# A mask through extra contraction rows, and matmuls that take turns between bands of the array

**Profiler page.** The page is one execution under the profiler, slowest core; times in us unless marked ns, Lnnn a source line. Parts: engine busy times, 40 slices in busy tenths (PEclk is TensorE's granted clock), DMA queues, the critical chain, the costliest instruction groups (busy, mean ns, idle before and its releaser), DMA issues. The chain is left out here.

```text
span 2026.0 us, 54933 instructions
## 1 busy us (share of the span) xinstructions
PE 1625.5 (80%) x20878; PEld 1283.6 (63%) x20879; DVE 1258.9 (62%) x3872; ACT 766.4 (38%) x1402; POOL 443.5 (22%) x455
## 2 busy tenths in 40 slices
PE   6999966434899992687888887878888499999998
PEld 4787743224898891576777777777777345555554
DVE  4665656563566663576777676877776555555554
ACT  3445421112333330344444443444443244444443
POOL 1000107777100003332333332333310000000000
PEclk9999975556999996798998898999889699999999
DMA  1111122123522225554555454554540100000000
GB/s 42 32 31 33 39 84 81 51 66 93 74 70 68 69 61 106 100 102 86 98 95 101 94 104 87 101 95 94 100 83 13 30 0 11 14 12 10 10 10 16
DMA packets 126822, 124.89 MB, mean 62 GB/s; under 512 B 14324, under 2 KB 97268, under 8 KB 126536
## 3 DMA queue, kind: packets, MB, share of 16 engines
q1 hardware_dynamic: 108968, 99.06, 23.0%
q0 software_dynamic: 9248, 19.25, 4.3%
q10 hardware_dynamic: 8448, 4.20, 0.7%
HBM read 79.25 MB, written 43.19 MB: 60 GB/s over the span
## 5 line engine op out<-in xcount | busy, mean ns | idle before, releaser
L2038 PE MATMUL d_bank<-d_prod,d_w_f 128*128 128x512 f32 x320 | 174.0, 626 | 10.2 <-DVE d_prod L1947 9.2
L1432 DVE TENSOR_TENSOR c_att<-c_bank,c_pos 32x64 f32<-32x64 f32 x512 | 128.0, 250 | 50.4 <-ACT c_pos L1288 22.8
L1818 ACT ACTIVATE d_hid<-d_bank 128x512 f32<-128x512 f32 x160 | 95.0, 594 | 146.7 <-PE d_bank L2031 127.5
L1609 PE MATMUL c_bank<-c_prob,k_posv 128*32 128x32 f32 x4096 | 130.7, 196 | 24.0 <-issue 24.0
L1950 DVE TENSOR_TENSOR d_prod<-d_hid,d_bank 128x512 f32<-128x512 f32 x128 | 87.5, 685 | 96.2 <-ACT d_hid L1818 96.2
L1609 PEld LDWEIGHTS c_bank<-c_prob,k_posv 128*32 128x32 f32 x4096 | 127.7, 113 | 26.2 <-issue 25.1
L977 PE MATMUL e_bank<-w_w,e_hT 128*128 x1152 | 142.8, 278 | 0.2 <-DVE e_hT L934 0.2
L934 DVE TENSOR_SCALAR e_hT<-e_bank,w_b 128x256 f32<-128x256 f32 x288 | 119.3, 477 | 34.6 <-PE e_bank L48 34.6
L46 PE MATMUL d_bank<-d_xT_h,d_w_h 128*128 128x512 f32 x192 | 140.3, 731 | 0.0
L1541 PEld LDWEIGHTS c_bank<-c_q_ops,c_k_ops 96*128 96x128 bf16 x4096 | 126.8, 99 | 20.9 <-issue 10.1
L977 PEld LDWEIGHTS e_bank<-w_w,e_hT 128*128 128x128 f32 x1152 | 137.6, 195 | 0.4 <-issue 0.4
(11 more groups left out here) (361 smaller groups left out, 3826.2 us busy)
## 6 DMA issues: line engine op xcount, KB each, us to landing
c_k_ops<-c_k_parts SPq DMA_DIRECT2D x96, 256.0 KB
c_q_ops<-c_q_parts SPq DMA_DIRECT2D x96, 128.0 KB, 3.5
e_xs<-x_slots SPq DMA_DIRECT2D x72, 128.0 KB, 2.1
y_slots<-e_y SPq DMA_DIRECT2D x72, 128.0 KB, 1.9
c_k_parts<-c_k_p SPq DMA_DIRECT2D x16, 512.0 KB
a_ctx_f<-in_ctxT SPq DMA_DIRECT2D x16, 256.0 KB, 2.8
x<-in_x SPq DMA_DIRECT2D x16, 256.0 KB, 3.0
w_w<-in_w SPq DMA_DIRECT2D x16, 256.0 KB, 5.7
```

Source lines behind the costliest of these rows:

```text
L1432: ins = dve.tensor_tensor(att[k * SQ:(k + 1) * SQ, bs, t], out[:, k // 2, :, t], pos[u * SQ:(u + 1) * SQ, :, k, bs].rearrange("p t b -> p ...
L1609: ins = pe.matmul(out, posv[:, at:at + 2 * DP], prob[:, i::2, :, t, :], start=t % QT == 0 and i == 0, stop=i == 1, skip_group_check=True)
L1818: act.activation(hid[:, u % 2, :], ps_h[u % 2][:], ACT.Tanh if u < SC else ACT.Gelu, scale=0.5 if u < SC else 1.0).then_inc(m["hid_ready"], 1)
L2038: pe.matmul(ps_out[par][:], w_f[:, at:at + D], prod[:, b, :], start=u == 0, stop=u == UNITS - 1).then_inc(m["prod_free"], 1)
```

**Timings so far.**

- median of 3 runs: 2024.29 us (2019.19 to 2027.74)
- the profiled execution: 2027.76 us, span 2026.0 us
- mean granted TensorE clock: 0.889 of full
- TensorE busy, matmul: 1625.5 us (80%)
- VectorE busy: 1258.9 us (62%)
- ScalarE busy: 766.4 us (38%)
- GpSimd busy: 443.5 us (22%)
- third stage, 1200 to 1400 us of the span: TensorE / VectorE / ScalarE busy: 164.1 / 147.0 / 87.0 us of 200
- same stretch: granted clock, mean busy share of the DMA engines: 0.91, 0.51

**Computes.**

```python
A = jnp.einsum('bhtd,bhsd->bhts', q, k)
Brel = jnp.einsum('bhtd,tsd->bhts', q, pos_k)
scores = (A + Brel) / math.sqrt(DK)
m = mask[:, None, :, :] == 0
scores = jnp.where(m, neg, scores)
attn = jax.nn.softmax(scores, axis=-1)
attn = jnp.where(m, 0.0, attn)
x = jnp.einsum('bhts,bhsd->bhtd', attn, v)
x = x + jnp.einsum('bhts,tsd->bhtd', attn, pos_v)
```

**Change tried.** The mask's matmul goes. The stationary operand of the position products gets four more rows (one per batch of the group), the moving operand four rows of ones and zeros that pick the batch, loaded once. The four rows of a bank's mask are refilled per group by a DMA from ScalarE's queue, out of a scratch in DRAM, into which SyncE stores each supertile's mask. The mask is loaded in another layout. In three loops the order of matmuls is changed so that neighbours write different bands of output partitions.

```diff
 # phase_a, output product
-                        for b in range(2):
-                            for c in range(NC):
+                        for c in range(NC):
+                            for b in range(2):
...
+KM = KT + QB
...
-        self.posk = sb("posk", [KT, S, 2, S], BF16)
+        self.posk = sb("posk", [KM, S, 2, S], BF16)
...
 # SyncE
-                    sp.dma_start(mask_i[:], g.d["maskT"][:, bass.ds(n * W, W)]).then_inc(m["mask_loaded"], 16)
+                    sp.dma_start(mask_i[:], g.d["mask"][bass.ds(n * P, P), :]).then_inc(m["mask_loaded"], 16)
+                def store_mask(n, par):
+                    sp.wait_ge(m["mask_ready"], n + 1)
+                    sp.dma_start(mask_scratch[par].rearrange("h b q n -> (h b q n)").rearrange("(p n) -> p n", p=P),
+                                 mask[:].rearrange("p t h s -> p (t h s)")).then_inc(m["mask_stored"], 16)
...
                 load_inputs(0, 0)
+                store_mask(0, 0)
                 spread(0, 0)
...
                     sp.wait_ge(m["v_done"], s + 1)
-                    sp.wait_ge(m["mask_ready"], s + 1)
                     load_inputs(s + 1, 1 - par)
+                    store_mask(s + 1, 1 - par)
                     spread(s + 1, 1 - par)
...
 # GpSimd, once
+                pool.dma_start(q_ops[KT:KM, :, :, :, :, :].rearrange("k a h b t c -> k (a h b t c)"), g.d["batch_rows"]
+                               ).then_inc(m["batch_rows"], 16)
...
 # ScalarE
+                def mask_rows(n, par, i):
+                    act.wait_ge(m["mask_stored"], 16 * n + 16)
+                    act.dma_start(posk[KT:KM, i % (S // QT) * QT:(i % (S // QT) + 1) * QT, :, :].rearrange("k t h s -> k (t h s)"),
+                                  mask_scratch[par, i // (S // QT), :, i % (S // QT), :]).then_inc(mask_spread[i % (S // QT)], 16)
...
                         copy_scores(s, i)
+                        if i + S // QT < GROUPS:
+                            mask_rows(s, par, i + S // QT)
+                        elif not last:
+                            mask_rows(s + 1, 1 - par, i + S // QT - GROUPS)
...
 # VectorE
-                    dve.tensor_scalar(mask[0:S, par, :, :, :].rearrange("p b t c -> p b c t"),
-                                      mask_i[:].rearrange("p (b c t) -> p b c t", c=2, t=S), 0.0, MASKED,
-                                      ALU.is_equal, ALU.mult).then_inc(m["mask_ready"], 1)
+                    if since(n, 1):
+                        dve.wait_ge(m["mask_stored"], 16 * n)
+                    dve.tensor_scalar(mask[:], mask_i[:].rearrange("p (t s) -> p t s", s=S).unsqueeze(2)
+                                      .to_broadcast([P, W // P, 2, S]), 0.0, MASKED, ALU.is_equal, ALU.mult
+                                      ).then_inc(m["mask_ready"], 1)
...
 # TensorE, scores
-                    pe.matmul(ps_s[i % 4][:], eye2[:].rearrange("k h s -> k (h s)"),
-                              mask[:, par, b0 // 2:(b0 + QB) // 2, t0:t0 + QT, :].rearrange("p b t c -> p b (t c)").unsqueeze(2)
-                              .to_broadcast([P, QB // 2, HP, 2 * QT]),
-                              start=True, stop=False)
...
-                                      q_ops[:, par, h, bb // 2, t0:t0 + QT, bb % 2], start=False, stop=False)
+                                      q_ops[0:KT, par, h, bb // 2, t0:t0 + QT, bb % 2], start=b == 0 and h == 0,
+                                      stop=False, skip_group_check=True)
...
 # TensorE, position_scores
+                    pe.wait_ge(mask_spread[i % (S // QT)], 16 * (BPS // QB * s + i // (S // QT) + 1))
...
 # TensorE, position_values
-                    for t in range(S):
-                        w = HP // 2 * BPS
-                        out = ps_z[t // QT * SQ:(t // QT + 1) * SQ, t % QT * w:(t % QT + 1) * w]
+                    w = HP // 2 * BPS
+                    for j in range(QT):
                         for i in range(2):
-                            at = (2 * t + 1 - i) * DP
-                            ins = pe.matmul(out, posv[:, at:at + 2 * DP], prob[:, i::2, :, t, :],
-                                            start=t % QT == 0 and i == 0, stop=i == 1, skip_group_check=True)
+                            for u in range(S // QT):
+                                t = u * QT + j
+                                at = (2 * t + 1 - i) * DP
+                                ins = pe.matmul(ps_z[u * SQ:(u + 1) * SQ, j * w:(j + 1) * w], posv[:, at:at + 2 * DP],
+                                                prob[:, i::2, :, t, :], start=j == 0 and i == 0, stop=i == 1,
+                                                skip_group_check=True)
...
 # TensorE, attend
-                        for h in range(HP):
+                        for h in (0, 2, 1, 3, 4, 6, 5, 7):
...
+                pe.wait_ge(m["batch_rows"], 16)
...
-                            pe.wait_ge(m["mask_ready"], s + 1)
```

More of the change, by code:

```diff
@@ L1007, in __init__ @@
         self.head_f = sb("head_f", [P, 2])
-        self.eye2 = sb("eye2", [P, 2, S], BF16)
         self.eye = sb("eye", [P, P], BF16)
         self.pick = sb("pick", [P, QB, P], BF16)
-        self.posk = sb("posk", [KT, S, 2, S], BF16)
+        self.posk = sb("posk", [KM, S, 2, S], BF16)
         self.posv = sb("posv", [P, (2 * S + 1) * DP])
         self.v = sb("v", [P, BPS, HP, VW])
-        self.mask = sb("mask", [P, 2, BPS // 2, S, 2], BF16)
         self.max_t = sb("max_t", [P, 2, P], BF16)
@@ L1035, in prepare @@
         pool.memset(self.v[:].rearrange("p b c w -> p (b c w)"), 0.0).then_inc(zeroed, 1)
-        pool.memset(self.mask[:].rearrange("p a b s c -> p (a b s c)"), 0.0).then_inc(zeroed, 1)
         pool.memset(self.max_t[:].rearrange("p a s -> p (a s)"), 0.0).then_inc(zeroed, 1)
@@ L1039, in prepare @@
         pool.memset(pick_f[:], 0.0).then_inc(picked, 1)
-        pool.wait_ge(zeroed, 5)
+        pool.wait_ge(zeroed, 4)
         pool.wait_ge(picked, 1)
@@ L1045, in prepare @@
                 pool.memset(self.v[h * S:(h + 1) * S, :, i::2, at:at + HD], 1.0).then_inc(zeroed, 1)
-        pool.wait_ge(zeroed, 9)
+        pool.wait_ge(zeroed, 8)
         for i in range(2):
@@ L1054, in prepare @@
         pool.tensor_copy(self.eye[:], g.ident[:]).then_inc(made, 1)
-        for h in range(2):
-            pool.tensor_copy(self.eye2[:, h, :], g.ident[:, 0:S]).then_inc(made, 1)
         pool.tensor_tensor(self.bk_h[:], self.head_f[:], self.bk[:].to_broadcast([P, 2]), ALU.mult).then_inc(made, 1)
@@ L1066, in prepare @@
         pool.tensor_tensor(pos_p[:, 2, :], pos_r[:], pos_p[:, 1, :], ALU.subtract).then_inc(split, 1)
-        pool.wait_ge(made, 6)
+        pool.wait_ge(made, 4)
         pool.tensor_tensor(self.w_l[:], self.w_f[:, 0:2, :], self.w_h[:].bitcast(F32), ALU.subtract).then_inc(made, 1)
@@ L1076, in prepare @@
         pool.wait_ge(spread, 16 * 2 * len(TERMS))
-        pool.wait_ge(made, 7)
+        pool.wait_ge(made, 5)
 def phase_c(nc, g):
@@ L1093, in phase_c @@
         k_scratch = nc.dram_tensor("c_k_parts", [3, P, 2 * W], BF16).ap()
+        mask_scratch = nc.dram_tensor("c_mask_rows", [2, BPS // QB, QB, S // QT, QT * 2 * S], BF16).ap()
         w_f, w_h, w_l, bq, bk_h, head_f = g.k.w_f, g.k.w_h, g.k.w_l, g.k.bq, g.k.bk_h, g.k.head_f
-        eye, eye2, pick, posk, posv, v, tiny = g.k.eye, g.k.eye2, g.k.pick, g.k.posk, g.k.posv, g.k.v, g.k.tiny
-        mask, max_t = g.k.mask, g.k.max_t
+        eye, pick, posk, posv, v, tiny = g.k.eye, g.k.pick, g.k.posk, g.k.posv, g.k.v, g.k.tiny
+        max_t = g.k.max_t
         slot_i, y = sb("slot_i", [P, TPS, TOP], I32), sb("y", [P, TPS, TOP, D])
@@ L1106, in phase_c @@
         ctx_h, ctx_l = sb("ctx_h", [P, W], F32R), sb("ctx_l", [P, W], F32R)
-        mask_i = sb("mask_i", [S, W], I32)
+        mask_i, mask = sb("mask_i", [P, W * S // P], I32), sb("mask", [P, W // P, 2, S], BF16)
         q_f, k_f = sb("q_f", [P, W]), sb("k_f", [P, BPS, 2, S])
         q_p, k_p = sb("q_p", [P, 3, W], BF16), sb("k_p", [P, 3, BPS * 2 * S], BF16)
-        q_ops = sb("q_ops", [KT, 2, HP, BPS // 2, S, 2], BF16)
+        q_ops = sb("q_ops", [KM, 2, HP, BPS // 2, S, 2], BF16)
         k_ops = sb("k_ops", [KT, 2, HP, BPS * 2 * S], BF16)
@@ L1119, in phase_c @@
         names = ("cleared", "noted", "fenced", "fetched", "summed", "taken", "var", "rooted", "newton",
-                 "ctx_loaded", "mask_loaded", "mask_ready", "xn_ready", "xt_done", "xT_hi", "xT_lo", "ctx_hi", "ctx_lo",
+                 "ctx_loaded", "mask_loaded", "mask_ready", "mask_stored", "batch_rows", "xn_ready", "xt_done", "xT_hi", "xT_lo", "ctx_hi", "ctx_lo",
                  "q_done", "k_done", "q_ready", "k_ready", "qk_p1", "qk_r1", "qk_p2", "qk_p3", "q_stored", "k_stored",
@@ L1125, in phase_c @@
         m = dict(zip(names, map(sem, names)))
+        mask_spread = [sem(f"mask_spread{i}") for i in range(S // QT)]
         def slots(eng, body, tail):
@@ L1304, in _ @@
                 root_of(0)
+                for i in range(S // QT):
```

(19 more changed lines are left out.)

**Predicted.** The prediction took TensorE, busy about 82% of the third stage, to bound the kernel except where it waits for VectorE or a transfer. Its sum was 2024 - 17 - 19 + 4 = 1992 us, range 1940 to 2026.

**Outcome.** The edit hardly moved the run time (+0.38%).

| | before | after |
|---|---|---|
| median of 20 runs | 2031.16 us | 2038.61 us |
| lowest to highest | 2019.19 to 2042.55 | 2029.85 to 2049.90 |
| ratio after / before | | 1.0038, 95% interval 1.0021 to 1.0055 |
| span of the profiled execution | 2026.0 us | 2037.1 us |
| TensorE busy / mean granted clock | 1625.5 us / 0.889 | 1544.6 us / 0.843 |

What follows compares the result with a forecast made beforehand.

Steps and rivals of the forecast that it cites:

- The key store moves some 7 us back: Third stage, steady state: the first key store waits behind the mask in group 2; absorbed, so charged nothing.
- The strongest way to slower: Delayed key stores push operand loads some 5 us past the start of 15 supertiles: 2067 us; all slower outcomes 0.10.
- The mask matmul: Third stage: removing 128 mask matmuls frees 33 us of TensorE's time, of which 17 us count.
- these four of eight groups: Per supertile, mask matmuls not hidden by VectorE's position adds or query-operand loads: 4 x 0.26 x 16 = 17 us.
- The small transfers from ScalarE's queue: Eight per supertile, issued four groups ahead from a queue with idle time: charged nothing.
- The band turns, 19 us: Reordered matmuls in three loops: 3.5 + 12 + 3 = 19 us saved.
- The term for the position values: 3 ns off each of 4096 position-value passes: 12 us saved.
- the query product: First stage, query-side product: 3.4 ns off each of 1024 passes, 3.5 us saved.
- the attend passes: 1.5 ns off each of 2048 attend passes: 3 us saved.
- Little of it hidden.: Claim that little of the 19 us from the band turns would be hidden behind other waits.
- The first supertile, 4 us once: At the start of the third stage, the first supertile's keys wait for its mask: about 4 us added once.

**Why the prediction was wrong.**

The forecast was 1992 us (1940 to 2026) and faster; the kernel became slower by 0.38%, to 2038.61 us. Of the 47 us between the two, 7 us are the start: the sum began at 2024 us, the median of three runs, and over 20 runs the kernel before took 2031.16 us.

**The main cause is the place of one transfer in SyncE's queue.** The store of the next supertile's mask was put ahead of the stores and loads of its key and query parts. That queue works in order, and VectorE makes the mask some 7 us after the first key part is ready. From there the chain key store, key loads, query store, query loads never catches up: TensorE waits 68.6 us in all, in 12 waits, for query operands at the start of its supertiles. With that store issued behind the keys, and nothing else changed, the kernel took 1997.95 us and the wait was 7.4 us. The order costs 41 us with the new order of matmuls (the band turns) and 49 us without them (2061.33 against 2012.21 us).

Step by step:

- *The key store moves some 7 us back, but "the query chain comes later still, so this should be absorbed".* This is the step that failed: a cost put at nothing that measured 41 us. I compared when the key part was ready with when the query part was ready, and left out that four stores and four batches of loads follow each other in one queue, each store waiting for its landing. Between the first key store and the last query store there were 31 us before (1199.95 to 1230.96), much of it waiting for the parts; after, the same four steps took 22.6 us (1217.60 to 1240.23) with no slack left, and ended 4.5 us after the last part was ready. The strongest way to slower had named this very mechanism, with 5 us per supertile, but priced it from the full forecast gain (2067 us) and gave all slower outcomes together a chance of 0.10. It added 75 us; the wait measured 68.6 us and its price in time 41 us, in part because, with the store behind the keys, other stops of TensorE inside the position values rose from 36.1 to 55.9 us. It deserved more than a tenth.
- *The mask matmul, 17 us of the 33 us that it held TensorE up.* The size came: the mask rows with the store behind the keys, without band turns, took 19 us less than before (ratio 0.9897, 0.9864 to 0.9929). That just these four of eight groups count is not shown. The small transfers from ScalarE's queue, charged at nothing, cost TensorE no wait: ahead of the position products that read the mask rows it was never idle.
- *The band turns, 19 us.* The total was near the 13 us that they gave alone (ratio 0.9915) by luck: one term was far too small, and nearly all of what it left out was lost again. The term for the position values, 3 ns off a pass, was mis-sized: 4096 passes went from 130.7 to 48.4 us, 20 ns off each. I had scaled from the first stage, where the product that already turned has 64-column operands in two bands; these have 32 columns in four. In the first stage the query product went from 39.6 to 33.0 us, about twice the forecast. What the attend passes gave is not settled: 79.8 to 80.0 us with the turns alone, 79.6 to 74.9 us between the two kernels with mask rows and the store behind the keys, where 3 us were forecast. Both savings together, 36 us in the sum, measured 33 us once the store stood behind the keys (2031.18 to 1997.95 us), and that too is partly this luck.
- *"Little of it hidden."* Wrong too. With the band turns alone, 65 of the 80 us came back as stops: TensorE idle inside a run of position values in which the program has no wait (24.0 us before, 88.6 us with the turns).
- *The first supertile, 4 us once.* Came, and somewhat larger: from its first key part being ready to its first scores there were 35.2 us before (777.8 to 813.0), 41.6 us after (770.1 to 811.7) and 37.8 us with the store behind the keys. That the first scores start no later than before is because the stage had begun some 8 us earlier.
- *The clock* was not in the sum. From 860 to 1500 us it was granted at 0.91 before and 0.79 after. TensorE has longer idle stretches: ahead of one supertile of the kernel after it was granted the full 2.4 GHz, waited 5.35 us for the query operands, and was then granted 0.50 of it, 1.2 GHz, from 1249 to 1257 us. The score transposes, the same work in both kernels, went from 92.8 to 110.4 us. Only a part of that belongs to the wait for the query operands, and so to the 41 us: with the store behind the keys those transposes came down to 104.4 us.

The change's pace was 47.9 us a supertile against 47.4 before (from the start of the first supertile's position values to that of the last's, 15 apart); with the store behind the keys it was 45.3.

**What to carry to other kernels.**

When a transfer is added to an in-order queue, write down for each later entry when its data is ready and when it would leave; one entry whose data comes late delays all behind it, also those that had slack against each other. Put it behind the entries that the next stage needs first: here that was worth 2% of the kernel. And when the busiest engine gets shorter work, look for what else comes at its own pace, transfers of operands and the instructions themselves, before counting the gain.

**What the runs showed of the hardware.**

**Neighbouring matmuls in different 32-column bands overlap.** At a granted clock of 1.00, 133 passes took 1.51 us (11 ns each) in four bands in turn, where 243 in one band after the other took 7.58 us (31 ns each); from the timelines after and before:

```profile
1212.71 1.51 PE L1628 MATMUL c_bank<-c_prob,k_posv 128*32 128x32 f32 x133
1215.27 1.38 PE L1628 MATMUL c_bank<-c_prob,k_posv 128*32 128x32 f32 x123 [1.05 <-issue]
```

```profile
1201.97 7.58 PE L1609 MATMUL c_bank<-c_prob,k_posv 128*32 128x32 f32 x243
1211.94 0.59 PE L1609 MATMUL c_bank<-c_prob,k_posv 128*32 128x32 f32 x13 [2.40 <-issue]
```

The Trainium skill's page "TensorE: Matmul & The Clock Gate", in its Part 3 on packing small matmuls, says that matmuls whose outputs lie in different column bands run concurrently, 2.38 times for three bands of 32. This case agrees: 2.8 times in four bands, although each f32 matmul's two passes stay in one band.

**Dense short matmuls seem to outrun their instructions.** With the position values turning over four bands, TensorE stopped inside runs of 256 passes in which the program has no wait, and the stops come 128 passes apart. Each pass has its weight load, so that is 256 instructions, and the page before lists the queue of kind instruction with 133 packets and 2.18 MB, 16.4 kB each:

```profile
q8 instruction: 133, 2.18, 0.5%
```

The stops were 24.0 us before, 88.6 us with the turns alone, 48.3 us with the turns and short key loads, and 36.1 us in the whole change, where the key loads leave late. That TensorE waits for its instructions there is a reading: no row names the fetch. The Trainium skill's page "Runtime: NRT & Kernel Launch", in its section on instruction fetch mechanics, says that instructions come in blocks of 16 KiB, 256 of them, by a DMA queue of the sequencer's own. The trace agrees in the spacing and in the size of the packets. The same section calls the cost of crossing a block mostly hidden; if the reading is right, it was up to 5.59 us at one block here, and the measurement decides.
